# First x in four tiles by ScalarE's queue, the second ctx turned ahead of the first attention, half of the first scalings on VectorE

**Profile.** How to read it: one execution, slowest core, us unless ns; L and a number is a source line. 1 busy time by engine, 2 the same in 40 slices (tenths; PEclk the granted TensorE clock), 3 DMA queues, 4 the chain that set the end, 5 groups by cost and what they waited for, 6 DMA issues and landing times. The chain is left out here.

```text
span 1050.3 us, 17885 instructions
## 1 busy us (share of the span) xinstructions
PE 1014.6 (97%) x5598; PEld 893.8 (85%) x5599; DVE 712.6 (68%) x1406; ACT 555.2 (53%) x1030; POOL 448.0 (43%) x423
## 2 busy tenths in 40 slices
PE   5889999999999999999999999999999999999896
PEld 4678788788888888999989999888998899988885
DVE  5656656455687776777777777776777777767451
ACT  4573353353234565566655566556565655665552
POOL 1201202001021755666466564566565566565423
PEclk9799999999999999999999999999999999999898
DMA  7300210101315777788777787777787778786635
GB/s 260 137 13 10 82 51 21 61 1 61 103 55 180 196 176 172 179 179 209 174 194 179 175 203 170 201 172 171 168 202 181 187 181 174 177 211 161 159 87 67
DMA packets 84354, 150.69 MB, mean 143 GB/s; under 512 B 8240, under 2 KB 43312, under 8 KB 84304
## 3 DMA queue, kind: packets, MB, share of 16 engines
q0 software_dynamic: 26000, 61.23, 30.8%
q1 hardware_dynamic: 58304, 88.81, 26.6%
HBM read 113.71 MB, written 36.31 MB: 143 GB/s over the span
## 5 line engine op out<-in xcount | busy, mean ns | idle before, releaser
L581 POOL DMA_INDIRECT out<-ys,add_idx x115 | 257.1, 2235 | 211.7 <-ACT ys L905 186.0
L1528 PE MATMUL bank<-eT,e_full 128*128 128x448 f32 (+1 forms) x512 | 182.3, 356 | 4.4 <-issue 4.4
L1527 PE MATMUL bank<-eT,e_full 128*128 128x448 f32 (+1 forms) x512 | 184.9, 361 | 0.2
L1529 PE MATMUL bank<-eT,e_full 128*128 128x448 f32 (+1 forms) x512 | 182.2, 356 | 0.0
L572 POOL DMA_INDIRECT eg<-xn_rows,idx x128 | 134.6, 1051 | 67.6 <-issue 27.7
L1528 PE MATMUL bank<-e_down,ehT 128*128 128x512 f32 (+1 forms) x288 | 112.9, 392 | 0.0
L1527 PE MATMUL bank<-e_down,ehT 128*128 128x512 f32 (+1 forms) x288 | 112.5, 391 | 0.0
L1529 PE MATMUL bank<-e_down,ehT 128*128 128x512 f32 (+1 forms) x288 | 112.5, 391 | 0.0
L918 ACT ACTIVATE eh<-bank 128x448 f32<-128x448 f32 (+1 forms) x64 | 33.5, 523 | 146.4 <-PE bank L1529 146.4
L1528 PEld LDWEIGHTS bank<-eT,e_full 128*128 128x128 f32 x512 | 97.4, 190 | 10.0 <-issue 5.0
L1527 PEld LDWEIGHTS bank<-eT,e_full 128*128 128x128 f32 x512 | 97.2, 190 | 6.1 <-issue 1.0
(11 more groups left out here) (222 smaller groups left out, 2273.8 us busy)
## 6 DMA issues: line engine op xcount, KB each, us to landing
raw<-in_L_ffn_w_gate SPq DMA_DIRECT2D x32, 704.0 KB, 5.8
raw<-in_L_ffn_w_up SPq DMA_DIRECT2D x32, 704.0 KB, 4.3
raw<-in_L_ffn_w_down SPq DMA_DIRECT2D x32, 512.0 KB, 4.5
raw<-in_L_ffn_w_down SPq DMA_DIRECT2D x32, 192.0 KB, 4.9
x_sb<-in_x SPq DMA_DIRECT2D x4, 1024.0 KB, 8.3
xn_rows<-xn SPq DMA_DIRECT2D x16, 256.0 KB, 2.0
out<-x_sb SPq DMA_DIRECT2D x16, 256.0 KB, 2.0
ctx_sb<-in_ctx SPq DMA_DIRECT2D x4, 512.0 KB, 3.6
```

The lines of the kernel that those rows point to most:

```text
L581: pool.indirect_dma_start(out=out_rows, in_=ys[j][0:rows, :], in_offset=None, out_offset=bass.IndirectOffsetOnAxis(ap=add_of(q, j)[0:rows, ...
L1527: pe.matmul(ps, lhs[0], rhs[0], start=start, stop=False)
L1528: pe.matmul(ps, lhs[0], rhs[1], start=False, stop=False)
L1529: return pe.matmul(ps, lhs[1], rhs[0], start=False, stop=stop)
```

**Timings so far.**

| | before |
|---|---|
| median of 3 runs | 1049.13 us |
| profiled execution | 1052.08 us, its span 1050.3 us |
| TensorE busy (PE) | 1014.6 us, 97% |
| VectorE busy (DVE) | 712.6 us, 68% |
| ScalarE busy (ACT) | 555.2 us, 53% |
| GpSimd busy (POOL) | 448.0 us, 43% |
| mean granted clock | 0.986 |
| DMA | 150.69 MB, 143 GB/s over the span |

**Computes.**

```python
xl = layernorm(x)                                   # 4 x 512 x 512
q, k = ctx @ Wq.T + bq, ctx @ Wk.T + bk             # ctx 4 x 512 x 256; q, k 4 x 512 x 128
att = softmax(q @ k.T, axis=-1)                     # 4 x 512 x 512
x = x + tanh(g_xattn) * einsum('bln,bmn->blm', xl, att)
xn = layernorm(x)
scores = softmax(xn @ wg_router.T)                  # 32 experts, the best 6 of each row
y = sum over the 6 of weight * (silu(xn @ w_gate[e]) * (xn @ w_up[e])) @ w_down[e]   # F = 352
sh = (silu(xn @ ws_gate) * (xn @ ws_up)) @ ws_down  # 704 wide
out = x + tanh(g_ffn) * (y + sh)
```

**Modification.** The first x is loaded by four transfers issued from ScalarE's queue at its very start, each with a semaphore of its own, where one transfer by SyncE, behind the loads of ctx and the small weights, brought it before. VectorE starts its statistics tile by tile. The shared expert's weights are still issued once x is in, and the second ctx is now issued ahead of them. Of the first xl and of the first probabilities, ScalarE makes tiles 0 and 1 and VectorE tiles 2 and 3 (before, VectorE made all four of xl, and ScalarE all four of the probabilities). ctx of batch 1 is turned behind the first probabilities, ahead of the four products of attention, and queries and keys of batch 1 come before the first turn of xn. The third and fourth xn of batch 0 go to a buffer of their own, laid over memory that the shared expert's h takes later. The third piece of the shared gate and up weights gets its rest later on VectorE.

```diff
@@ -111,6 +111,9 @@
...
         hT_lo = h_home.enter_context(nc.sbuf_tensor("hT_lo", [P, KS - 1, L], F32R))
         h_home.close()
+        more_home = ExitStack()
+        xn_more = more_home.enter_context(nc.sbuf_tensor("xn_more", [P, 2, D], F32))
+        more_home.close()
         ehT = sb("ehT", [P, KF, 2 * MAIN], F32R)
@@ -212,6 +215,7 @@
...
         add_of = lambda q, j: S["add_idx"][q][:, j:j + 1]
         x_tile = lambda t: x_sb[:, t % RING, :]
+        xn_tile = lambda f, lt: xn_more[:, lt - 2, :] if f == 0 and lt >= 2 else A["xn"][lt % 2][:]
@@ -219,6 +223,7 @@
...
         small_loaded = sem("small_loaded")
         x_in = [sem(f"x_in{b}") for b in range(B)]
+        x_tile_in = [sem(f"x_tile_in{lt}") for lt in range(LT)]
         ctx_loaded = sem("ctx_loaded")
@@ -232,11 +237,13 @@
...
         rstd_done = sem("rstd_done")
         xl_done = sem("xl_done")
+        xl_first = sem("xl_first")
         energy_done = sem("energy_done")
...
         recip_done = sem("recip_done")
         prob_done = sem("prob_done")
+        prob_first = sem("prob_first")
         attend_done = sem("attend_done")
@@ -427,7 +434,7 @@
             def store_xn(b, lt):
                 sp.wait_ge(xn_done, b * LT + lt + 1)
-                sp.dma_start(xn_dram[(b * LT + lt) * P:(b * LT + lt + 1) * P, :], A["xn"][lt % 2][:]
+                sp.dma_start(xn_dram[(b * LT + lt) * P:(b * LT + lt + 1) * P, :], xn_tile(b, lt)
                              ).then_inc(xn_stored[lt % 2], 16)
@@ -443,8 +450,10 @@
...
             sp.dma_start(g_raw[:, 0:1], g_xattn.partition_broadcast(P)).then_inc(small_loaded, 16)
             sp.dma_start(g_raw[:, 1:2], g_ffn.partition_broadcast(P)).then_inc(small_loaded, 16)
-            load_x(0)
-            sp.wait_ge(x_in[0], 16)
+            sp.wait_ge(tp_psum, unit(0, "ctx1")[0] + 1)
+            load_ctx(1)
+            for lt in range(LT):
+                sp.wait_ge(x_tile_in[lt], 16)
             load_shared()
@@ -453,8 +462,6 @@
...
                 load_x(b)
-            sp.wait_ge(tp_psum, unit(0, "ctx1")[0] + 1)
-            load_ctx(1)
             for r in range(B):
@@ -660,6 +667,9 @@
         @block.scalar
         def _(act):
+            for lt in range(LT):
+                act.dma_start(x_sb[:, lt, :], x_rows[lt * P:(lt + 1) * P, :]).then_inc(x_tile_in[lt], 16)
+
             def round_unit(u, par, dst, cols=512, shape=None):
@@ -740,8 +750,9 @@
             def norm_x2(f, lt):
                 act.wait_ge(rstd_done, f * (1 + LT) + 2 + lt)
-                act.wait_ge(xn_stored[lt % 2], 16 * (1 + (LT // 2) * f + lt // 2))
-                act.activation(A["xn"][lt % 2][:], x_tile(f * LT + lt), ACT.Identity,
+                if f or lt < 2:
+                    act.wait_ge(xn_stored[lt % 2], 16 * (1 + (LT // 2) * f + lt // 2))
+                act.activation(xn_tile(f, lt), x_tile(f * LT + lt), ACT.Identity,
                                bias=A["shift"][:, LT + lt:LT + lt + 1], scale=A["rstd"][:, LT + lt:LT + lt + 1]
@@ -779,6 +790,8 @@
...
                 if i == 0 and s:
                     act.wait_ge(down_done, LT * s)
+                if s == 0 and i < 2:
+                    act.wait_ge(xn_stored[i], 16 * (1 + LT // 2))
                 m = P if i < KS - 1 else HALF
@@ -790,18 +803,22 @@
...
             qk_hi_part(0, 0)
             qk_hi_part(0, 1)
-            for mt in range(LT):
-                soft(0, mt)
-                if mt >= 2:
-                    x_hi(0, mt - 2)
+            norm_x(0, 0)
+            norm_x(0, 1)
+            soft(0, 0)
+            soft(0, 1)
+            x_hi(0, 0)
+            soft(0, 2)
+            x_hi(0, 1)
+            soft(0, 3)
             norm_prob(0, 0)
...
             x_hi(0, 2)
             x_hi(0, 3)
-            norm_prob(0, 2)
-            norm_prob(0, 3)
             for mt in range(LT):
                 att_hi(0, mt)
+            ctx_hi(1, 0)
+            ctx_hi(1, 1)
             for t in range(KS):
@@ -845,6 +862,22 @@
...
                     down_hi(2)
                     down_hi(3)
+                if r == 0:
+                    norm_x2(r, 2)
+                    qk_hi_part(1, 0)
+                    qk_hi_part(1, 1)
+                    xn_hi(r, 0)
+                    xn_hi(r, 1)
+                    norm_x2(r, 3)
+                    xn_hi(r, 2)
+                    xn_hi(r, 3)
+                    norm_x(1, 0)
+                    norm_x(1, 1)
+                    soft(1, 0)
+                    soft(1, 1)
+                    down_hi(4)
+                    down_hi(5)
+                    continue
                 if r + 1 < B:
@@ -862,9 +895,6 @@
...
                     soft(r + 1, 1)
                     xn_hi(r, 3)
-                    if r == 0:
-                        down_hi(4)
-                        down_hi(5)
                 else:
@@ -1077,7 +1107,9 @@
             def stats_part(f, lt):
-                if lt == 0:
+                if f == 0:
+                    dve.wait_ge(x_tile_in[lt], 16)
+                elif lt == 0:
                     dve.wait_ge(x_in[f], 16)
@@ -1110,7 +1142,13 @@
...
                 dve.wait_ge(qk_psum, 2)
                 dve.tensor_scalar(A["xl"][:, lt, :], x_tile(lt), A["rstd"][:, lt:lt + 1], A["shift"][:, lt:lt + 1],
-                                  ALU.mult, ALU.add).then_inc(xl_done, 1)
+                                  ALU.mult, ALU.add).then_inc(xl_first, 1)
+
+            def norm_prob_first(mt):
+
+                dve.wait_ge(recip_done, mt + 1)
+                dve.tensor_scalar(A["prob"][mt][:], A["prob"][mt][:], A["r_row"][:, mt:mt + 1], None, ALU.mult
+                                  ).then_inc(prob_first, 1)
@@ -1300,34 +1338,36 @@
             ctx_lo(0, 0)
             ctx_lo(0, 1)
+            stats_part(0, 0)
             rest_unit(2, 0, A["wqkT"][0][:].rearrange("p a c d -> p (a c) d"),
...
             rest_unit(3, 1, A["routT"][:, 0:KD, 0, :], A["routT"][:, 0:KD, 1, :], KD * E,
                       lambda v: v.rearrange("p (c e) -> p c e", e=E))
-            for lt in range(LT):
+            for lt in range(1, LT):
                 stats_part(0, lt)
...
             qk_lo_part(0, 0)
             qk_lo_part(0, 1)
-            norm_first(0)
-            norm_first(1)
+            norm_first(2)
             row_max(0, 0)
             row_max(0, 1)
+            norm_first(3)
             row_max(0, 2)
             row_max(0, 3)
-            norm_first(2)
-            norm_first(3)
             x_lo(0, 0)
...
             for mt in range(LT):
                 recip(0, mt)
+            norm_prob_first(2)
+            norm_prob_first(3)
             x_lo(0, 2)
...
             for mt in range(LT):
                 att_lo(0, mt)
+            ctx_lo(1, 0)
+            ctx_lo(1, 1)
             gate_up_lo(0)
             gate_up_lo(1)
-            gate_up_lo(2)
             dve.wait_ge(tanh_done, 1)
@@ -1376,6 +1416,20 @@
...
                     if first:
                         down_lo(2 + lt)
+                if r == 0:
+                    qk_lo_part(1, 0)
+                    qk_lo_part(1, 1)
+                    xn_lo(0, 0)
+                    xn_lo(0, 1)
+                    stats_x(1)
+                    xn_lo(0, 2)
+                    xn_lo(0, 3)
+                    row_max(1, 0)
+                    row_max(1, 1)
+                    gate_up_lo(2)
+                    recip(1, 0)
+                    recip(1, 1)
+                    continue
                 if r + 1 < B:
@@ -1556,7 +1610,10 @@
...
             def turn_x(f, lt):
-                pe.wait_ge(xl_done, f * LT + lt + 1)
+                if f == 0 and lt >= 2:
+                    pe.wait_ge(xl_first, lt - 1)
+                else:
+                    pe.wait_ge(xl_done, f * LT + lt + 1 - (2 if f else 0))
                 turn(f, f"x{lt}", [A["xl"][:, lt, c * P:(c + 1) * P] for c in range(KD)])
@@ -1569,7 +1626,10 @@
...
             def turn_prob(f, mt):
-                pe.wait_ge(prob_done, f * LT + mt + 1)
+                if f == 0 and mt >= 2:
+                    pe.wait_ge(prob_first, mt - 1)
+                else:
+                    pe.wait_ge(prob_done, f * LT + mt + 1 - (2 if f else 0))
                 turn(f, f"att{mt}", [A["prob"][mt][:, c * P:(c + 1) * P] for c in range(KD)])
@@ -1583,7 +1643,7 @@
             def turn_xn(f, lt):
                 pe.wait_ge(xn_done, f * LT + lt + 1)
-                turn(f, f"xn{lt}", [A["xn"][lt % 2][:, c * P:(c + 1) * P] for c in range(KD)])
+                turn(f, f"xn{lt}", [xn_tile(f, lt)[:, c * P:(c + 1) * P] for c in range(KD)])
@@ -1713,6 +1773,8 @@
...
             for mt in range(LT):
                 turn_prob(0, mt)
+            turn_ctx(1, 0)
+            turn_ctx(1, 1)
             for r in range(B):
@@ -1736,14 +1798,16 @@
...
                 for lt in range(LT):
                     attend(r, lt)
-                if r + 1 < B:
+                if shared and r + 1 < B:
                     turn_ctx(r + 1, 0)
```

(4 more changed lines are left out.)

**Predicted.** TensorE, busy 97% of the span, was taken to bound the kernel; 3 + 0.5 + 0.5 - 0.7 gave about 3.3 us less, so 1045.8 us, range 1043.2 to 1048.8.

**Outcome.** Change in run time: -0.35%.

| | before | after |
|---|---|---|
| median | 1050.74 us (11 runs, 1048.74 to 1052.33) | 1046.40 us (11 runs, 1044.49 to 1048.96) |
| ratio, with its 95% interval | | 0.9965 (0.9955 to 0.9975) |
| span of the profiled execution | 1050.3 us | 1044.3 us |
| TensorE busy | 1014.6 us | 1010.8 us |

The kernel is 3.7 us faster by the ratio (0.0035 x 1050.74), with an interval of 2.6 to 4.7 us; 3.3 us were forecast.

What follows compares the result with a forecast made beforehand.

Steps and rivals of the forecast that it cites:

- Second ctx and order: From the first attention's last product to the first logits: queries and keys need only the last add; about 3 us won.
- fewer waits among the four xn: In the chain of the four xn behind the first attention: fewer waits, 0.5 us won.
- moved, not removed, partly into waits: Turning the second ctx ahead of the attention: its 1.03 us is moved, partly into waits between turns.
- Early x: At the start: x statistics come some 3 us sooner, but energies wait for the keys' rounding, so little counts.
- a later ctx: At the start: 1 MB of x shares DMA engines with the first ctx, 0.5 to 1 us later; 0.7 in the sum.
- worst case: First ctx and three weight loads land 3 us later, ctx turns delay attention 2 us: 1050 us; slower had chance 0.09.
- Divided scaling: Ahead of the first attention: splitting the scaling between two engines brings the attention some 0.5 us forward.
- The clock was 0.63 in 30 to 40 us; I expect no change: TensorE's clock in 30 to 40 us: stays at 0.63, with nothing for it in the sum.
- What it wins there should reach the end whole: TensorE hardly stops after about 60 us, so what it wins or loses before then reaches the end whole.

**Why the prediction was right in its sum and where its steps missed.**

The change moved the turns of the second ctx ahead of the first attention, put queries and keys of batch 1 directly behind it, gave the third and fourth xn a buffer of their own, loaded the first x early in four tiles by ScalarE's queue and divided the first scalings between ScalarE and VectorE. The forecast was 3.3 us less, 1045.8 us; measured were a ratio of 0.9965 (0.9955 to 0.9975), 3.7 us, and a median of 1046.40 us.

**The main cause** is the second ctx ahead of the attention, with queries and keys behind it. With the two ctx turns put back behind the attention and all else of the change kept, the kernel took 1050.0 us, ratio 1.0003 (0.9991 to 1.0014): the whole gain was gone. With this part alone on the kernel before (with the buffer for the third and fourth xn and the later third piece of the shared weights), it took 1045.98 us, ratio 0.9964 (0.9946 to 0.9981): the whole gain was there. What it takes away is TensorE's wait for VectorE's rest of ctx, which stood behind four adds and statistics: 2.81 us before, 2.82 us with the turns put back, against 0.96 us for the last add with the change. It also puts a turn that has to be made anyway into the 1.41 us gap ahead of the attention, of which 0.65 us are left. Behind the first logits the idle time of TensorE was 15.75 to 16.78 us in the profiles of the kernel before, of the whole change and of its three variants, lowest with the turns put back, so what the turns won was not lost or made there. How the 3.7 us divide between shorter waits and a higher clock is not settled: to the first logits the two profiles have 2.56 us less idle time and 1.70 us less in the same matmuls.

Step by step:

- *Second ctx and order, forecast 3 us, and 0.5 us for fewer waits among the four xn: held in size.* With ctx and order alone TensorE's idle time up to the first logits fell from 19.50 to 15.76 us, 3.74 us, while its busy time rose by 0.91 us at a lower clock. In the profile of the whole change, from the end of the attention's products to the first product of queries and keys passed 1.12 us (44.61 to 45.73) against 4.35 (45.28 to 49.63), 0.5 of which was the first turn of xn, which now comes later. From there to the logits it took 8.41 instead of 8.77 us although that turn is now in it, so 0.86 us less where 0.5 was forecast. The whole stretch behind the attention is 3.59 us shorter (3.23 + 0.36), for 3.5 forecast. One reason given was wrong: the third and fourth xn did not wait for stores before. The stores of the first two had been issued by 44.7 us and took 2.1 us at most, while the third and fourth were made at 50.29 and 53.75 us, each straight behind ScalarE's rounding of a turned xn, which came late behind the wait for ctx. With the change the third is made at 45.99 us.
- *The ctx turns "moved, not removed, partly into waits": right, but the sum put it at nothing.* From the first turn of probabilities to the attention passed 6.77 us instead of 5.94, so 0.83 us are lost ahead of the attention.
- *Early x, "little of that counts", and 0.5 to 1 us for a later ctx: the direction held, the size was too small.* This term was mis-sized. The first ctx landed 0.63 us later, but the query, key and router weights behind it were delayed more: their turn came at 8.53 instead of 7.17 us, 1.36 us later. Of this 1.04 us were left at the energies, as more products of queries and keys had the higher clock, where the sum took 0.7. The forecast had these weights only in its worst case. With x loaded by SyncE again and the rest of the change kept, the turn came at 7.08 us, and the kernel took 1045.29 us, ratio 0.9949 (0.9931 to 0.9967), an interval that overlaps with that of the whole change, so that the loss is shown at the start and not in the time. The profile had nothing for an early x to win: the energies waited for the rounded queries and keys. The Trainium skill, "DMA: Bandwidth & Descriptors", section "Issuing engines are not separate DMA queues", says that transfers started by different engines interleave on the same 16 DMA engines; by that rule, the trace agrees: the router weights took 6.1 us from issue to landing instead of 3.1, though their own queue issued them at the same moment (2.40 us).
- *Divided scaling, forecast 0.5 us: held in the traces, not settled by the times.* From the first energies to the first turn of probabilities passed 8.75, 8.76 and 8.79 us in the three kernels that had it (the whole change, the one with the ctx turns put back, the one with x by SyncE) and 9.41, 9.59 and 9.46 us in the three with the first stage of before up to there, 0.6 to 0.8 us more. The kernel with ctx and order alone took 10.45 us, but its energies ran at the lower clock and cannot be compared. With the division added to ctx and order the ratio was 0.9949, without it 0.9964, and the intervals overlap.
- *"The clock was 0.63 in 30 to 40 us; I expect no change": this step failed.* The stretch had 0.77, the attention's 48 products took 11.99 instead of 13.87 us, and TensorE's busy time to the logits fell by 1.70 us with the same matmuls. Not all of that belongs to the change: a kernel with the unchanged program of this stage had 0.77 in its profile as well, and 12.42 us for the products. What can be said of the change is the mean over the runs: 0.9895 in eleven runs against 0.9875 in 23 of the kernel before. Over 1048 us that difference is 2.1 us of full clock, an estimate of the most that the clock can have given in the mean.
- *"What it wins there should reach the end whole": nearly.* The profiles differ by 4.26 us at the logits and by 6.0 us at the end, the ratio says 3.7 us. The further 1.74 us are not idle time (16.18 us before, 16.55 after) but matmuls at a higher clock (975.72 us before, 973.61 after). Between the logits and the end lie two stalls of TensorE in the experts' stage, which the forecast did not have: 1.87 us at 399 us and 2.54 us at 977 us before, 1.59 us at 394 us and 3.35 us at 971 us after, after some of which the clock is at the lower level for some microseconds (0.79 in 968 to 984 us in both kernels).

Put together for the way to the first logits, the steps that the forecast had give 3.59 us behind the attention and 0.66 us by the divided scaling, less 1.04 us by the early x and 0.83 us by the ctx turns ahead of the attention: 2.38 us. The attention's products, 1.88 us shorter by the clock, bring it to 4.26 us. The forecast of 3.3 us was thus right about where the gain lies, but it came out so near partly by luck: one loss was too small in it, one was left out, and the clock, which was not in it at all, made up for them.

**What to carry to other kernels.**

Where an engine that sets the end waits for a slow chain on another one, look for independent work of the next batch that can be put ahead of that chain; here a turn moved 14 us forward, with the products that need it directly behind the attention, brought the whole 3.8 us. The turn made the attention only 0.83 us later, as 0.76 us of it went into a gap that was idle anyway. Do not load early what nothing waits for: with 1 MB of x on a second queue TensorE's turn of the small weights came 1.36 us later. Judge a gain of a few microseconds by the ratio over many runs and by the same stretch in several profiles, and not by two profiles or by idle time alone, as slower matmuls hide idle time: with one and the same program before it, the same 48 products took 13.87 us in one and 12.42 us in another.

**What was not expected of the hardware.**

- The spread between runs of one kernel goes with the clock. In the ten runs with eight turns added at 65 us, the mean granted clock went from 0.991 to 0.985 and the time from 1045.69 to 1051.33 us: 0.006 x 1048 = 6.3 us of full clock against 5.6 us measured. The Trainium skill, "TensorE: Matmul & The Clock Gate", Part 1, section "What's actually happening", has the reduced clock as the default which activity releases, and not the other way round; the traces agree that stalls come before it: after an idle 2.54 us at 977 us the clock was down (0.79 in 968 to 984 us), and without that stall it stayed at 1.00.
- Eight more instructions of the kind "turn" on TensorE, wherever they stood, made a stall of 2.54 us at the loop's end vanish in both kernels that had them, and made that near 397 to 400 us longer (2.39 and 3.00 us instead of 1.87). The profile puts these waits down to nothing ("issue"). The Trainium skill, "Runtime: NRT & Kernel Launch", section "Instruction fetch mechanics", says that instructions are fetched in blocks and that a taken branch to a block not yet there has to wait for a fetch; the runs show that the stalls change with eight instructions more ahead of them, wherever these stand, and no run here shows the fetch itself.
- A gap filled by work of no use (eight turns ahead of the attention) gave 1046.29 us, ratio 0.9964 (0.9948 to 0.9980), as much as the whole change, though TensorE had more to do. It had the highest clock of all, 0.991. How much of that is the filled gap and how much the position of the code stays open: the same eight turns elsewhere gave 0.9988 (0.9972 to 1.0004).
